# Grouping the P*V products of two key tiles and moving the causal mask into the softmax seeds, in query blocks 2 and 3 of an attention + MoE layer

## The edit

In blocks 2 and 3 the `values` of two key tiles are issued one after the other at every odd key tile, and none at even ones. There, too, the mask product on TensorE is left out; instead VectorE makes a second table of seeds, `masked_m` (the spread maxima plus the mask), beside `minus_m`, and ScalarE seeds the 128 diagonal columns from it and the rest of the tile from `minus_m`, with two copies for one. Both tables are bf16 and lie where the fp32 table lay.

```diff
--- before.py
+++ after.py
@@ -174,7 +174,8 @@
         OT = C[:, :]
         wo_raw = D[:, 0:4096].rearrange("p (h e) -> p h e", h=H)
         Pacc = D[:, 0:2048].rearrange("p (r s q) -> p r s q", r=2, s=2)
-        minus_m = D[:, 2048:4096].rearrange("p (r s q) -> p r s q", r=2, s=2)
+        minus_m, masked_m = (D[:, 2048:4096].bitcast(BF16).rearrange("p (r w s q) -> p w r s q", r=2, w=2, s=2)[:, w]
+                             for w in range(2))
 
         stage = xnTl[:, :, :].rearrange("p k s -> p (k s)").bitcast(F32)[:, 0:2 * RAW].rearrange("p (r c) -> p r c", r=2)
         kvt = WEl[:, 0:6, :].rearrange("p a b -> p (a b)")
@@ -702,7 +703,14 @@
                 c0, bk = max(kt - TC * qc, 0) * P, 2 * (kt % ST_RING)
 
                 act.wait_ge(exp_done, CR_EXP - ST_RING + first_kt(qc) + p * tiles_of(qc) + kt + 1)
-                copy(ps[:, bk:bk + 2, c0:], minus_m[:, p % 2, :, c0:]).then_inc(seeded, 1)
+                if kt < TC * qc or qc < 2:
+                    copy(ps[:, bk:bk + 2, c0:], minus_m[:, p % 2, :, c0:]).then_inc(seeded, 1)
+                    return
+                c1 = c0 + P
+                ins = copy(ps[:, bk:bk + 2, c0:c1], masked_m[:, p % 2, :, c0:c1])
+                if c1 < CQ:
+                    ins = copy(ps[:, bk:bk + 2, c1:], minus_m[:, p % 2, :, c1:])
+                ins.then_inc(seeded, 1)
 
             def seed_head(p, s):
 
@@ -1139,7 +1147,13 @@
                 if (qc, p) == (0, 1):
 
                     dve.wait_ge(rot_lo, 4 * NG)
-                V.tensor_copy(minus_m[:, p % 2, s, :], ps[:, spread_bank(qc, p, s), :]).then_inc(wide_done, 1)
+                wide = ps[:, spread_bank(qc, p, s), :]
+                ins = V.tensor_copy(minus_m[:, p % 2, s, :], wide)
+                if qc >= 2:
+                    ins = V.tensor_tensor(masked_m[:, p % 2, s, :].rearrange("p (j c) -> p j c", j=TC),
+                                          wide.rearrange("p (j c) -> p j c", j=TC),
+                                          mask_kq.unsqueeze(1).broadcast_to([P, TC, P]), ALU.add)
+                ins.then_inc(wide_done, 1)
 
             def pair(qc, p):
 
@@ -1697,7 +1711,7 @@
                     pe.wait_ge(seeded, first_kt(qc) + p * tiles_of(qc) + kt + 1)
                 for k, v in ((KTh, qh), (KTh, ql), (KTl, qh)):
                     ins = T.matmul(ps[:, bk, c0:], k[:, keys], v, start=False, stop=True, skip_group_check=True)
-                if j >= 0:
+                if j >= 0 and qc < 2:
                     ins = T.matmul(ps[:, bk, c0:c0 + P], identb, mask_kq, start=False, stop=True,
                                    skip_group_check=True)
                 if s:
@@ -1773,10 +1787,16 @@
                     between(3 * kt)
                     scores(qc, p, kt, 1)
                     between(3 * kt + 1)
-                    if kt >= LAG:
-                        values(qc, p, kt - LAG)
-                    elif p:
-                        values(qc, p - 1, KT - LAG + kt)
+                    if qc < 2:
+                        group = range(kt - LAG, kt - LAG + 1)
+                    else:
+
+                        group = range(kt - LAG - 1, kt - LAG + 1) if kt % 2 else ()
+                    for v in group:
+                        if v >= 0:
+                            values(qc, p, v)
+                        elif p:
+                            values(qc, p - 1, KT + v)
                     between(3 * kt + 2)
                 between(3 * KT)
```

## The computation

```python
scores = einsum('bhqd,bhkd->bhqk', qs, ks_) * scale     # 16 heads, d = 128 + 64
scores = where(causal, scores, finfo.min)
attn   = softmax(scores, axis=-1)
out    = einsum('bhqk,bhkd->bhqd', attn, v)
```

## Baseline

| | before |
|---|---|
| time, median of 3 runs | 1321.38 us (1318.53 to 1322.85) |
| the profiled execution: its time, its span | 1322.26 us, 1320.5 us |
| TensorE matmul busy | 1170.6 us (89%) |
| VectorE busy | 833.7 us (63%) |
| ScalarE busy | 799.0 us (61%) |
| GpSimd busy | 735.4 us (56%) |
| mean granted TensorE clock | 0.968 |

### One profiled run, no edit

The page is one execution under the profiler, slowest core; times in us unless marked ns, Lnnn a source line. Parts: engine busy times, 40 slices in busy tenths (PEclk is TensorE's granted clock), DMA queues, the critical chain, the costliest instruction groups (busy, mean ns, idle before and its releaser), DMA issues. The chain is left out here.

```text
span 1320.5 us, 19781 instructions
## 1 busy us (share of the span) xinstructions
PE 1170.6 (89%) x6552; PEld 539.8 (41%) x6563; DVE 833.7 (63%) x2104; ACT 799.0 (61%) x1237; POOL 735.4 (56%) x444
## 2 busy tenths in 40 slices
PE   3997999999998999999999899999999999778820
PEld 2633455444443533333333523333333335467610
DVE  6556787666668766665657775667656715745546
ACT  3634662766664566766765467777777783356632
POOL 0045540564654167666776068887778893425545
PEclk9989999999999999999999999999999999989965
DMA  9135300110111010000011001000000000466844
GB/s 280 36 88 132 85 1 1 52 30 17 25 41 33 8 44 21 9 17 17 17 32 40 10 3 57 25 24 6 20 24 25 13 12 17 74 127 207 190 131 135
DMA packets 63031, 70.25 MB, mean 53 GB/s; under 512 B 10080, under 2 KB 52448, under 8 KB 62816
## 3 DMA queue, kind: packets, MB, share of 16 engines
q1 hardware_dynamic: 56656, 56.26, 15.9%
q0 software_dynamic: 4864, 10.51, 3.5%
q10 hardware_dynamic: 1424, 2.38, 0.7%
HBM read 37.51 MB, written 14.83 MB: 40 GB/s over the span
## 5 line engine op out<-in xcount | busy, mean ns | idle before, releaser
L567 POOL TENSOR_TENSOR D<-D,B 128x1024 f32<-128x1024 f32 (+3 forms) x256 | 513.6, 2006 | 136.7 <-ACT B L759 119.2
L759 ACT ACTIVATE B<-ps 128x1024 f32<-128x1024 f32 (+1 forms) x320 | 286.1, 894 | 216.5 <-PE ps L1699 146.3
L1124 DVE TENSOR_REDUCE mxp<-ps 128x1 f32<-128x512 f32 x384 | 263.6, 690 | 192.6 <-PE ps L1673 190.9
L1720 PE MATMUL ps<-B,kv 128*64 128x512 f32 (+3 forms) x1280 | 304.0, 555 | 2.7 <-ACT C L646 2.4
L646 ACT ACTIVATE ps<-D 128x1024 f32<-128x1024 f32 (+3 forms) x327 | 288.3, 883 | 24.1 <-DVE D L1142 14.5
L1699 PE MATMUL ps<-A,KTh 128*128 128x512 f16 (+3 forms) x768 | 209.6, 355 | 2.7 <-ACT ps L646 2.7
L560 POOL TENSOR_TENSOR D<-B 128x1024 f32<-128x1024 f32 (+1 forms) x32 | 71.0, 2219 | 224.3 <-ACT B L759 224.3
L1126 DVE CUSTOM_DVE_ANT_0 ps<-ps,c 128x128 f32<-128x128 f32 (+3 forms) x256 | 127.0, 497 | 60.6 <-PE ps L1673 56.3
L1673 PE MATMUL ps<-KTh,A 128*128 128x512 f16 (+3 forms) x384 | 136.2, 358 | 8.2 <-DVE mxp L1124 7.0
L1699 PE MATMUL ps<-A,KTl 128*128 128x512 f16 (+3 forms) x384 | 136.0, 354 | 0.0
L1699 PEld LDWEIGHTS ps<-A,KTh 128*128 128x128 f16 x768 | 66.1, 98 | 101.5 <-issue 51.8
(11 more groups left out here) (273 smaller groups left out, 1792.3 us busy)
## 6 DMA issues: line engine op xcount, KB each, us to landing
results<-B SPq DMA_DIRECT2D x64, 128.0 KB
xnTl<-in_L_ffn_experts_gate_up SPq DMA_DIRECT2D x16, 256.0 KB, 2.7
A<-in_L_attn_wq SPq DMA_DIRECT2D x4, 768.0 KB, 21.4
B<-in_L_attn_x SPq DMA_DIRECT2D x5, 512.0 KB, 5.7
D<-in_L_attn_wo SPq DMA_DIRECT2D x2, 1024.0 KB, 21.4
A<-C SPq DMA_DIRECT2D x16, 128.0 KB, 2.3
A<-C SPq DMA_DIRECT2D x32, 64.0 KB, 2.0
A<-stg SPq DMA_DIRECT2D x16, 128.0 KB, 2.3
```

Source lines behind the costliest of these rows:

```text
L567: nc.gpsimd.tensor_tensor(acc[:, :, c0:], acc[:, :, c0:], Pr[:, kt % P_RING, :, c0:], ALU.add).then_inc(sum_done, 1)
L759: nc.scalar.activation(Pr[:, kt % P_RING, :, c0:], ps[:, 2 * (kt % ST_RING):2 * (kt % ST_RING) + 2, c0:], ACT.Exp, scale=SM_SCALE).then_in ...
L1124: V.tensor_reduce(most, rough, AX.X, ALU.max).then_inc(mx_free, 1)
L1720: ins = T.matmul(ps[LORA * s:LORA * (s + 1), BK_O, c0:], kv[:, kt, 0:LORA], Pr[:, kt % P_RING, s, c0:], start=(kt == 0), stop=(kt == KT - 1))
```

## Timing with the edit

Faster: a run takes 0.81% less time than it did.

The changed kernel takes 1310.43 us (median of 20 runs) against 1321.36 us (20 runs of the kernel before): ratio 0.9919, 95% interval 0.9906 to 0.9933; the medians are 10.9 us apart. The forecast was 1304 us. One of the 20 runs took 5857 us, which nothing here explains; the ratio leaves it out, and it hardly moves the median. The profiled execution spans 1308.7 us against 1320.5 us.

A forecast was written before the change was run, and what follows sets the result against it. The prediction took TensorE's matmul starts to bound blocks 2 and 3: 1321.4 - 27 (grouping) - 8 (mask) + 13 (back-to-back maxima products) + 5 (second seed table) = 1304 us, range 1288 to 1321.

The forecast's parts named there:

- TensorE sets the pace in blocks 2 and 3, without idle time: Blocks 2 and 3: TensorE's matmuls follow without idle time, so the distance between their starts counts.
- The saving: Blocks 2 and 3: 112 P*V switches of about 0.24 us go, -27 us; 128 mask products of 0.06 us, -8 us.
- Back-to-back products: Maxima products at even key tiles: waiting for banks loses some 0.2 us, some 65 times, +13 us.
- lost weight load: At back-to-back maxima products: an unhidden weight load, estimated at 0.1 us, is lost beside the bank release.
- Second seed table: VectorE: another pass of about 0.69 us per head; half of 32 delay the next bank 0.3 us each, +5 us.
- what comes back: Blocks 2 and 3: time given back by back-to-back maxima products, +13 us, and the second seed table, +5 us.
- The last pair of block 3: End of block 3: its P*V switches and mask products were counted as saved like every other pair's, 2.4 us.

The follow-up runs named there:

- the mask part alone: Two bf16 seed tables, split seeds and no mask product on TensorE, P*V still at every key tile, against the kernel before: 1321.59 us, ratio 0.9977.
- grouping alone: P*V of two key tiles back to back in blocks 2 and 3, mask product and fp32 table kept, against the kernel before: 1314.84 us, ratio 0.9933.

## Review

### Why the prediction was right, and where its terms were off

**Outcome.** About 35 us of TensorE work went, by the prices of the forecast, and 11 us of time; some 24 us came back. The main cause is that TensorE then waits for VectorE: two PSUM banks hold the products from which VectorE takes the row maxima, and P*V at every key tile had given it the time to free them. With VectorE's reductions cut to half in both kernels, the distance between them grew from 10.9 to 22 us, and in block 3's first seven pairs from 11.3 to 16.0 of the 16.8 us removed. In the kernel before, that cut left an ordinary pair of block 3 at 42.76 us: there the reductions had cost nothing. So 10 to 11 of the 24 us are shown to be the reductions; where the others lie is told below.

**"TensorE sets the pace in blocks 2 and 3, without idle time": true of some pairs alone.** In the kernel before TensorE already waited 8 times for the reductions, 8.0 us in all. These waits lie in six of the 16 pairs: the first of each block, block 2's last, and block 2's pairs 1, 3 and 5, counted from 0. Some 12 us of TensorE work were taken from these six, and together they became 0.6 us longer; the nine others (without block 3's last) became 13.8 us shorter. The gain of 1.23 us in block 3's first pair is in part the clock's, granted at 0.93 there before and at 0.97 after.

**The saving, forecast at 27 + 8 us: right.** One P*V step had cost 1.10 us with its switch, two together cost 1.96 us, 0.24 us saved for each of 112 pairs; and the mask part alone shortened a pair of block 3 by 0.45 us, 8 products of 0.06 us.

**Back-to-back products, forecast at 0.2 us, some 65 times, 13 us: right mechanism and number of times, wrong size.** In block 3 such a double loses 0.10 us (0.53 for 0.43 us), half of the forecast, and an ordinary pair has four. With the reductions cut to half the double takes 0.43 us, so the forecast's lost weight load is not there; the wait is for VectorE. With the doubles moved apart and nothing else changed, the kernel was 17 us faster than the kernel before instead of 10.9.

**Second seed table, forecast at 5 us: about right.** Without its pass an ordinary pair of block 3 is 0.40 us shorter, and the two blocks take 598.7 us for 602.3; in the pair ahead of block 2 and in its first, which kept it, it costs 0.8 and at least 1.1 us. With P*V still at every key tile the pass is free in an ordinary pair, so there it costs only because grouping took VectorE's reserve.

**The term that failed is what comes back: 18 us forecast, about 24 us measured. Most of what was missed lies in block 2**, priced like block 3. That the time came within 6 us is partly luck: doubles priced too high stood in for the pairs in which VectorE already held TensorE, which had no price of their own. In block 2 VectorE also rotates the queries of the next block, in every second pair. Timeline of the changed kernel in such a pair (L1687 products, L1132 reductions, L1121 the rotated queries' low half, L1555 the next projection):

```profile
491.55 0.79 PE L1687 MATMUL ps<-KTh,WEh 128*128 128x512 f16 x2
...
491.98 0.69 DVE L1132 TENSOR_REDUCE mxp<-ps 128x1 f32<-128x512 f32 x1
...
492.59 0.68 DVE L1121 TENSOR_TENSOR stg<-ps,stg 128x512 f16<-128x512 f32 x1
492.73 0.34 PE L1687 MATMUL ps<-KTh,WEh 128*128 128x384 f16 x1 [0.39 <-DVE mxp L1132]
...
493.33 0.28 PE L1555 MATMUL ps<-xnTh,WQh 128*128 128x256 f16 x1 [0.26 <-DVE stg L1121]
```

Three products stand in a row there, the third waits 0.39 us, and the projection behind it 0.26 us for the rotation. Such a pair lost 1.9 us of TensorE work and became 0.11 us shorter (34.57 to 34.46); the others, without rotation, 1.25 us. The last pair of block 2 grew by 0.29 us (63.36 to 63.65), and the first, where VectorE also places the tokens among the experts, by 1.86 us (35.49 to 37.35). In that pair the second table's pass pushed a small VectorE operation behind the start of a GpSimd addition:

```profile
468.52 2.34 POOL L568 TENSOR_TENSOR D<-D,B 128x1024 f32<-128x1024 f32 x1 [0.81 <-ACT B L767]
...
468.81 2.08 DVE L1316 TENSOR_TENSOR share<-share,rsum 128x8 f32<-128x8 f32 x1
```

It took 2.08 us, and TensorE waited 1.34 us for the reductions behind it. In all five kernels that make the table there it took 2.08 to 2.18 us, in the three that do not 0.17 us. In all block 2 went from 307.2 to 305.3 us, 2 us for 15 removed; with grouping alone it gave 1 us. With the cut reductions the two kernels differ there by 7.4 us, so the reductions explain 5.5 of the 13 us lost. The pairs without rotation then keep 1.84 of 1.92 us; those with it keep 0.56, and the wait of 0.26 us for the rotated queries stands as before. That the rest is the rotation and the other work of the first and last pairs is read from these waits; no run took it away.

**The last pair of block 3 was counted as saving 2.4 us, and cannot.** GpSimd's sums end it. Before, then after (P*V, VectorE's sum of GpSimd's result, the product that uses it):

```profile
1097.61 1.52 PE L1720 MATMUL ps<-B,kv 128*64 128x384 f32 x12
...
1101.60 1.25 DVE L1182 TRANSPOSE_TENSOR_REDUCE Lp<-D 128x32 f32<-128x1024 f32 x1 [6.49 <-POOL D L567]
...
1102.90 0.41 PE L1838 MATMUL ps<-Lp,c 128*32 128x64 f32 x8 [0.21 <-DVE Lp L1182]
```

```profile
1082.72 1.90 PE L1734 MATMUL ps<-B,kv 128*64 128x512 f32 x14
...
1089.10 1.25 DVE L1196 TRANSPOSE_TENSOR_REDUCE Lp<-D 128x32 f32<-128x1024 f32 x1 [8.98 <-POOL D L568]
...
1090.40 0.42 PE L1858 MATMUL ps<-Lp,c 128*32 128x64 f32 x8 [2.23 <-DVE Lp L1196]
```

TensorE is done 2.1 us earlier in the pair and waits 2.23 us instead of 0.21; the product that uses the sums starts 41.3 and 41.2 us after the pair's start.

**The account of the traces.** Block 2 gives 1.9 us, block 3's first seven pairs 11.3, its last 0.1; the pair ahead of block 2 takes back 0.8 (54.18 to 54.94 us; the same with the mask part alone, and 54.18 with grouping alone), and a lower clock behind the attention some 1.5 us in this execution: 11.0 us, where the spans differ by 11.8 and the medians by 10.9.

### What to carry to other kernels

Work that is removed from the pacing engine may have been the time in which another engine freed its buffers: when a long step is moved out of a sequence, write down the bank reuse distance on both sides, and spread what then stands back to back. A pair in which the pacing engine already waits for another one will not give the removed work back as time. Price each stage on its own, with what the feeding engine does besides in that stage. Where a stage's end hangs on another engine's sum, a faster pacing engine only waits longer there.

### What was not expected of the hardware

- With the mask part alone a VectorE operation of 8 columns took 2.09 us instead of 0.17 when it began 0.28 us after a GpSimd addition over 1024 columns, and ended with it; with the full change it took 2.08 us in the same place. The Trainium skill, "SBUF — State Buffer", section "SBUF: two separate sides", says that the two engines share a port pair under an exclusive lock held for the whole instruction, also for a VectorE operation with two SBUF inputs when the GpSimd operation reads SBUF, as this addition does; the trace agrees with 2.09 us, while reductions out of PSUM in the same kernel stay at 0.69 us beside such additions.
- After the 2.23 us wait at the end of the attention, the changed kernel's clock was granted at 0.93 on average over the next 24.0 us, a mixture of the 2.4 and the 1.2 GHz level. With the doubled products moved apart the like wait was followed by a full 1.00, and the same work took 22.4 us. So the drop comes in some executions and not in others:

```profile
1090.40:1114.40 24.00, 23.21 (x107) 14.26 (x108) 17.23 (x69) 5.09 (x12) 0.00 (x0) 0.93 0.07 23
```

```profile
1085.80:1108.20 22.40, 21.61 (x106) 13.79 (x107) 17.25 (x69) 5.09 (x12) 0.00 (x0) 1.00 0.08 24
```
